# Element-wise passes and small casts of the feed-forward stage given to GpSimd instead of VectorE

### Which function is being tuned?

```python
def layernorm(x, w, b):
    mu = jnp.mean(x, axis=-1, keepdims=True)
    var = jnp.mean(jnp.square(x - mu), axis=-1, keepdims=True)
    return (x - mu) * jax.lax.rsqrt(var + EPS) * w + b
def act_quant_fake(x):
    scale = 127.0 / jnp.clip(jnp.max(jnp.abs(x), axis=-1, keepdims=True), EPS, None)
    return jnp.clip(jnp.round(x * scale), -128.0, 127.0) / scale
...
h = layernorm(x, ln1_w, ln1_b)          # x: (16, 2048, 1024)
h = bitlinear(h, w1, b1)                # 1024 -> 4096, quantized operands
h = jax.nn.gelu(h, approximate=False)
h = layernorm(h, ln2_w, ln2_b)          # 4096 wide
out = bitlinear(h, w2, b2)              # 4096 -> 1024
...
x = x + _layernorm(out)
```

### Which lines change?

A second name, `pool`, is given to the arithmetic of GpSimd, with a semaphore of its own; it shares the instruction order and the record of waits with GpSimd's DMA queue. On it go the multiplication by and the addition of the normalization weights (`wexp1`, `bexp1` over 128x1024 and `wexp2`, `bexp2` over 128x4096, f16), the casts of the two bias rows to bf16 (1x512), and the copies of a scale column to bf16 (128x1). What each of them computes, and its place in the program, stays.

```diff
     def phys(pe):
+        if pe == "pool":
+            return "gpsimd"
         return pe.split(":")[0]
...
-        eng = getattr(self.nc, e)
-        kn = self.known[e]
+        eng = getattr(self.nc, "gpsimd" if e == "pool" else e)
+        kn = self.known[self.phys(e)]
...
+    sems["pool"] = es.enter_context(nc.semaphore("sem_pool"))
...
+    def PL(fn, rk, wk):
+        return S.emit("pool", fn, reads=rk, writes=wk)
...
-                V_(lambda g: g.tensor_tensor(h1b[:], h1b[:], wexp1[:], ALU.mult),
+                PL(lambda g: g.tensor_tensor(h1b[:], h1b[:], wexp1[:], ALU.mult),
                    ["h1", "wexp1"], ["h1"])
-                V_(lambda g: g.tensor_tensor(h1b[:], h1b[:], bexp1[:], ALU.add),
+                PL(lambda g: g.tensor_tensor(h1b[:], h1b[:], bexp1[:], ALU.add),
                    ["h1", "bexp1"], ["h1"])
...
-                V_(lambda g: g.tensor_copy(statb1[:], st(10)), ["sc1f"], ["statb1"])
+                PL(lambda g: g.tensor_copy(statb1[:], st(10)), ["sc1f"], ["statb1"])
...
-            V_(lambda g: g.tensor_copy(rstgb[:], rstgf[:]), ["rstgf"], ["rstgb"])
+            PL(lambda g: g.tensor_copy(rstgb[:], rstgf[:]), ["rstgf"], ["rstgb"])
...
-            V_(lambda g, hsl=hsl, tt2=tt2: g.tensor_tensor(
+            PL(lambda g, hsl=hsl, tt2=tt2: g.tensor_tensor(
                 hsl, hsl, wexp2[:], ALU.mult), [f"H2_{tt2}", "wexp2"], [f"H2_{tt2}"])
-            V_(lambda g, hsl=hsl, tt2=tt2: g.tensor_tensor(
+            PL(lambda g, hsl=hsl, tt2=tt2: g.tensor_tensor(
                 hsl, hsl, bexp2[:], ALU.add), [f"H2_{tt2}", "bexp2"], [f"H2_{tt2}"])
...
-            V_(lambda g: g.tensor_copy(statb1[:], st(26)), ["sc2f"], ["statb1"])
+            PL(lambda g: g.tensor_copy(statb1[:], st(26)), ["sc2f"], ["statb1"])
...
-                V_(lambda g: g.tensor_copy(rstgb[:], rstgf[:]), ["rstgf"], ["rstgb"])
+                PL(lambda g: g.tensor_copy(rstgb[:], rstgf[:]), ["rstgf"], ["rstgb"])
```

### What does the profiler show before the change?

How to read it: one execution, slowest core, us unless ns; L and a number is a source line. 1 busy time by engine, 2 the same in 40 slices (tenths; PEclk the granted TensorE clock), 3 DMA queues, 4 the chain that set the end, 5 groups by cost and what they waited for, 6 DMA issues and landing times.

```text
span 8671.9 us, 46767 instructions; the slowest of 8 cores (8620.1 to 8671.9 us)
## 1 busy us (share of the span) xinstructions
PE 2776.5 (32%) x11748; PEld 1067.6 (12%) x11908; DVE 2902.9 (33%) x5644; ACT 1547.0 (18%) x3025; POOL 397.5 (5%) x740
## 2 busy tenths in 40 slices
PE   0223232222221232213343334333443344334433
PEld 0111111111110111101011101110111011100111
DVE  1333333333444334443313332343224322432233
ACT  1222222212111121111111111111111111111111
POOL 0110000000001100010000000000000000000000
PEclk9665656556555655555565656655566556655666
DMA  3222222212212222122110011101110111001100
GB/s 103 35 35 34 36 33 37 34 29 29 35 39 39 33 27 38 39 39 50 38 44 27 21 40 44 34 21 33 44 37 21 31 44 41 21 29 42 44 22 27
DMA packets 206975, 314.12 MB, mean 36 GB/s; under 512 B 30102, under 2 KB 161430, under 8 KB 206714
## 3 DMA queue, kind: packets, MB, share of 16 engines
q0 software_dynamic: 44544, 134.26, 9.9%
q1 hardware_dynamic: 162170, 176.86, 6.7%
HBM read 243.90 MB, written 33.55 MB: 32 GB/s over the span
## 4 chain that ended last, share of the span: by engine, by line
DVE 28%; PE 24%; DMA 24%; issue 11%; ACT 11%; POOL 2%; DVEq 1%; ACTq 0%; SPq 0%; POOLq 0%
DMA s_qw1buf<-qw1s 13%; PE PA L904 6%; DMA s_Lbcbuf<-s_LTf 4%; PE PC L1020 3%; PE PD L1020 3%; DMA s_wstage<-w2T 3%; DMA s_wstage<-w1T 2%; PE PD L550 2%; PE PA L461 2%; PE PD L566 2%; DVE s_outstage L992 2%; DVE s_Sf L703 2%; DVE s_statp L959 2%; ACT s_H L952 1%; DVE s_qhtok L995 1%
## 5 line engine op out<-in xcount | busy, mean ns | idle before, releaser
L904 PE MATMUL PA<-s_qw1buf,s_qxfm 128*128 128x512 bf16 x2000 | 937.2, 601 | 822.4 <-DMA s_qw1buf<-qw1s 756.9
L913 DVE CAST s_rstgb<-s_rstgf 1x512 bf16<-1x512 f32 x128 | 53.1, 415 | 1697.9 <-DMA s_rstgf<-b 1697.9
L448 PE MATMUL PE<-s_identb,s_lnxtok 128*128 128x128 bf16 x256 | 37.4, 301 | 1614.8 <-ACT s_lnxtok L442 1584.2
L1020 PE MATMUL PC<-s_qw2sb,s_qhfm 128*128 128x512 bf16 x960 | 398.8, 415 | 336.6 <-DVE s_qhfm L1009 232.4
L1020 PE MATMUL PD<-s_qw2sb,s_qhfm 128*128 128x512 bf16 x1024 | 431.3, 421 | 135.8 <-DVE s_qhfm L1009 129.5
L920 ACT ACTIVATE s_H<-PA,s_c1col 128x512 f16<-128x512 f32 x256 | 173.5, 682 | 1475.8 <-PE PA L915 1475.6
L904 PEld LDWEIGHTS PA<-s_qw1buf,s_qxfm 128*128 128x128 bf16 x2048 | 176.2, 111 | 1572.9 <-issue 1561.7
L195 POOL DMA_DIRECT2D s_Lbcbuf<-s_LTf x512 | 270.0, 535 | 1954.6 <-ACT s_Equad L621 1560.5
L1013 ACT CAST s_qhfm<-PE 128x512 bf16<-128x512 f32 x128 | 74.9, 585 | 1466.8 <-PE PE L1002 1466.8
L1009 DVE CAST s_qhfm<-PE 128x512 bf16<-128x512 f32 x128 | 88.3, 690 | 587.4 <-PE PE L1002 587.4
L1002 PE MATMUL PE<-s_identb,s_qhtok 128*128 128x128 bf16 x1024 | 113.0, 241 | 419.3 <-DVE s_qhtok L995 419.3
(11 more groups left out here) (206 smaller groups left out, 5475.1 us busy)
## 6 DMA issues: line engine op xcount, KB each, us to landing
s_qw1buf<-qw1s SPq DMA_DIRECT2D x1024, 128.0 KB
s_wstage<-w1T POOLq DMA_DIRECT2D x64, 512.0 KB, 4.3
s_wstage<-w2T POOLq DMA_DIRECT2D x64, 512.0 KB, 3.9
s_Lbcbuf<-s_LTf POOLq DMA_DIRECT2D x512, 64.0 KB, 8.6
s_xstage<-x SPq DMA_DIRECT2D x32, 512.0 KB
y<-s_outstage POOLq DMA_DIRECT2D x32, 512.0 KB, 3.4
qw1s<-s_wqout POOLq DMA_DIRECT2D x32, 256.0 KB, 3.2
qw2s<-s_wqout POOLq DMA_DIRECT2D x32, 256.0 KB, 2.3
```

The costliest lines, as they stand in the source:

```text
L904: T_(lambda g, kc=kc, sl=sl, tt2=tt2: g.matmul(PA[:, tt2 * 512:(tt2 + 1) * 512], qxfm[:, kc * GT + tt2 * 128:kc * GT + (tt2 + 1) * 128], q ...
L1020: T_(lambda g, kc=kc, eh=eh, PT=PT, sl2=sl2, kq=kq: g.matmul(PT[:], qhfm[:, sl2 * 512 + kq * 128:sl2 * 512 + (kq + 1) * 128], qw2sb[:, kc ...
```

### How fast was the old version?

| | us |
|---|---|
| time, median of 3 (lowest to highest) | 8685.6 (8674.1 to 8692.39) |
| the profiled execution's own time | 8674.41 |
| span of its slowest core | 8671.9 |
| VectorE (DVE) busy | 2902.9 (33%) |
| TensorE (PE) busy | 2776.5 (32%) |
| ScalarE (ACT) busy | 1547.0 (18%) |
| GpSimd (POOL) busy | 397.5 (5%) |

### Faster or slower?

Run time went up by 5.3%.

The changed kernel takes 9141.01 us (median; 9129.54 to 9148.87) against 8675.39 us of the kernel before in the same comparison: a ratio of 1.0531 with a 95% interval of 1.0519 to 1.0542, or 466 us more. The forecast was 9235 us, between 9080 and 9400.

The account below looks back on a forecast made before the run. Normalizations were taken as unoverlapped: VectorE waits for ScalarE, TensorE behind both. Slower GpSimd passes (525 us) plus hand-overs and copies (25 us) gave about +550 us, hence 9235 us, between 9080 and 9400; slower 0.95.

Parts of the forecast that it names:

- The passes stay on the path on GpSimd: Both normalizations: the moved passes return in the same place on GpSimd; 191 us leave VectorE, which gets no other work.
- GpSimd at half of the maximum's rate: Normalization multiply and add: GpSimd passes estimated at 8.8 and 2.4 us, costing 525 us more over 64 of each width.
- the maximum's own rate: Normalization passes: at the maximum's about 1.08 ns per element of a row, GpSimd would cost 170 us more.
- the estimate made from it: Normalization passes: the skill's GpSimd add time gives 9.0 and 2.25 us a pass, 529 us more.
- Hand-overs and column copies: Engine hand-overs and scale-column copies: a guessed 0.4 us per tile and normalization, adding about 25 us.
- The cast of the bias row stays hidden: Bias-row cast ends 0.9 us before the matmul reading it, so a cast twice as long stays hidden.
- The strongest way to the other side: GpSimd runs the passes beside VectorE's work of the other tile; 191 us drop out, for 8495 us; faster 0.03.

### Why was the prediction right, and what it mis-sized?

The main cause of the 466 us: the multiply and add of both normalizations stand between ScalarE's pass and the maximum of the same tile, with no work of VectorE or TensorE beside them, and GpSimd takes 7.91 us for a pass of 128x4096 and 2.11 us for one of 128x1024, where VectorE takes 2.29 and 0.69 us. From the start of ScalarE's pass to the start of the maximum, a tile's second normalization grew from 8.70 to 20.03 us, by 11.33 us, and its first from 2.94 to 5.85 us, by 2.91 us; times 32 tiles, that is 363 + 93 = 456 us.

- *The passes stay on the path on GpSimd, because later VectorE instructions wait behind the maximum.* Right. With the two wide passes put back on VectorE the kernel was 103 us slower than before instead of 466; with all four back, 10 us slower. So the wide passes account for about 360 us and the narrow ones for about 93 us. VectorE's freed time went into waiting: ahead of the 32 wide maxima it sat idle 643.8 us in all, ScalarE's own pass included, against 128.2 us for that pass alone before.

- *GpSimd at half of the maximum's rate, so 8.8 and 2.4 us a pass and 525 us more in all.* This is the term that was mis-sized. The passes took 7.91 and 2.11 us, so the term was 64 x (7.91 - 2.29 + 2.11 - 0.69) = 451 us by their durations. The other bound that was named, the maximum's own rate of 1.08 ns per element for 170 us in all, was far too low. The factor of two between them was a guess that no row bore out, so that the range held is luck in part: with the maximum's own rate the forecast would have been about 8881 us. The Trainium skill (GPSIMD Engine Reference, Performance versus the Vector engine) has 4497 ns for a 2048-wide f32 add; the estimate made from it, 9.0 and 2.25 us, was 14% and 7% above what the trace shows for f16.

- *Hand-overs and column copies, 25 us.* Too much. The column copy takes 186 ns on GpSimd, yet TensorE starts 0.63 us after the start of the product that makes the copied scale, as before (4298.06 to 4298.69 us before, 4323.95 to 4324.58 us after). The two normalizations together grew by only 0.16 us per tile more than the passes' lengths, 5 us in all.

- *The cast of the bias row stays hidden.* Right for the first product, where it ends 0.76 us before its reader. The second cast of the second product is not hidden and was left out of the sum: TensorE's wait for it went from 21.3 to 28.3 us in all. With it the terms as measured, 451 + 5 + 7 us, make 463 of the 466 us.

- *The strongest way to the other side: GpSimd beside VectorE's work of the other tile, for 8495 us.* It did not come about, since VectorE's next instruction in program order is the maximum that needs the passes' result. In the one arrangement that was tried it would not have paid either. In a kernel whose GpSimd passes work on the weight tiles, so that nobody waits for them, they made VectorE's scaling and its small operations on two tensors wait, and it took 314 us more than a kernel without the passes, more than the 209 us that the passes cost on VectorE. An order that puts only operations which GpSimd does not hold up beside the passes was not tried. The Trainium skill (SBUF — State Buffer, Who interferes with whom) states that a VectorE operation with two SBUF inputs or in a two-port mode contends with a GpSimd operation that reads SBUF, that whoever comes first holds the shared ports for its whole instruction, and that a reduction never contends. This trace agrees: a product of one element per partition stretched from 0.16 to 2.67 us, the maximum kept 4.42 us. In the changed kernel itself this plays next to no part, because VectorE is idle while GpSimd's passes run: its scaling of 128x1024 elements took 746 ns before and after.

### What carries over to other kernels?

Moving work off a busy engine can gain only if that engine has other work to run meanwhile; here VectorE was 33% busy and the work moved had its reader right behind it, so the price was the plain difference of two durations, times the number of passes. Before giving elementwise passes to GpSimd, compare with VectorE's actual rows (0.56 ns per element of a row for f16 against 1.93 ns here), and look at what VectorE does meanwhile: even a product of one element per partition, if it reads two tensors, waited here for GpSimd's long pass to end.

### What did the runs show of the hardware?

Small VectorE operations stretched a great deal. Beside a 7.91 us pass of GpSimd, a product of 128x1 operands took 2.67 us instead of 0.16, and another small one 6.38 us instead of 0.22, each to the end of the pass. GpSimd's passes kept their 7.91 us, the 4.42 us maximum ran unhindered, and so did small operations that read one tensor, at 0.15 us.
